# Layer 0's first norm moves to GpSimd, and its experts start with 36 slots of the first 52 tiles while the last 12 tiles are routed among them

**Trace summary.** One profiled execution on the slowest core, in us unless ns is written; L12 is line 12 of the kernel. 1 busy time (PEld: TensorE's weight loads), 2 busy tenths in 40 slices (PEclk: granted clock), 3 DMA queues, 4 the chain that ended last, 5 costly groups with the idle time before them and its releaser, 6 DMA issues. The chain is left out here.

```text
span 987.5 us, 28464 instructions
## 1 busy us (share of the span) xinstructions
PE 808.6 (82%) x9490; PEld 669.7 (68%) x9490; DVE 637.2 (65%) x2166; ACT 576.6 (58%) x1341; POOL 518.2 (52%) x645
## 2 busy tenths in 40 slices
PE   2799999999999415999994478878858989869997
PEld 1577777777777315999983255555637868759996
DVE  5688889888889352444463499999844555325554
ACT  2698889889887203666663377777756631113332
POOL 5012166566574763444445777777101635716777
PEclk9999999999999557999997699999979989969999
DMA  7011122122125533444333233333140213244441
GB/s 221 23 35 35 29 61 61 56 63 62 57 69 179 161 88 95 131 130 133 138 107 90 64 79 80 83 80 77 32 146 23 104 57 120 107 133 146 137 124 53
DMA packets 73720, 90.58 MB, mean 92 GB/s; under 512 B 24048, under 2 KB 56181, under 8 KB 73104
## 3 DMA queue, kind: packets, MB, share of 16 engines
q1 hardware_dynamic: 53872, 48.91, 17.0%
q0 software_dynamic: 17152, 39.36, 12.0%
q10 hardware_dynamic: 2592, 0.95, 0.5%
HBM read 50.47 MB, written 35.01 MB: 87 GB/s over the span
## 5 line engine op out<-in xcount | busy, mean ns | idle before, releaser
L1184 POOL DMA_INDIRECT f_rows_in<-f_xn_all,f_pos_i x128 | 124.9, 976 | 48.4 <-issue 37.9
L787 POOL DMA_INDIRECT a_got<-f_rows_out,f_pos_i x128 | 123.0, 961 | 42.2 <-issue 35.7
L1582 POOL DMA_INDIRECT out<-f1e_y,f1e_ids x72 | 76.4, 1062 | 43.8 <-DVE f1e_y L1641 27.1
L1184 POOL DMA_INDIRECT f_rows_in<-f1r_xn_all,f_pos_i x64 | 61.4, 960 | 72.0 <-DVEq L1251 30.7
L1590 POOL DMA_DIRECT2D f_rows_out<-f0e_y x80 | 43.9, 548 | 87.4 <-DVE f0e_y L1644 69.8
L394 DVE TENSOR_REDUCE a_mx<-a_ps_s 128x16 f32<-128x1024 f32 x64 | 77.7, 1214 | 14.3 <-PE a_ps_s L617 14.2
L630 PE MATMUL a_ps_t<-ident,a_pr 128*128 128x128 f32 x512 | 77.5, 288 | 10.9 <-ACT a_both L565 5.0
L1694 ACT ACTIVATE f0e_hT<-f0e_ps_h,f0e_w 128x256 f32<-128x256 f32 (+1 forms) x160 | 63.7, 449 | 38.4 <-PE f0e_ps_h L1724 38.4
L1644 DVE TENSOR_TENSOR f0e_y<-f0e_ps_y,f0e_w 128x256 f32<-128x256 f32 (+1 forms) x80 | 31.8, 397 | 80.0 <-PE f0e_ps_y L1734 80.0
L533 ACT ACTIVATE a_prT<-a_ps_t 128x512 f32<-128x512 f32 x128 | 69.5, 594 | 18.2 <-PE a_ps_t L630 18.2
L630 PEld LDWEIGHTS a_ps_t<-ident,a_pr 128*128 128x128 f32 x512 | 56.9, 144 | 33.9 <-ACT a_pr L526 21.4
(11 more groups left out here) (302 smaller groups left out, 2000.5 us busy)
## 6 DMA issues: line engine op xcount, KB each, us to landing
f1e_x<-f_rows_in SPq DMA_DIRECT2D x32, 272.0 KB, 2.8
f0e_x<-f_rows_in SPq DMA_DIRECT2D x64, 128.0 KB, 2.0
f_rows_out<-f0e_y POOLq DMA_DIRECT2D x64, 128.0 KB, 2.0
f_w<-in_f_w SPq DMA_DIRECT2D x16, 257.0 KB
x_sb<-in_x SPq DMA_DIRECT2D x4, 1024.0 KB, 6.4
ctxT<-in_ctxT SPq DMA_DIRECT2D x32, 128.0 KB, 5.6
a_kx<-a_kb SPq DMA_DIRECT2D x128, 32.0 KB
a_ctxT<-in_ctxT SPq DMA_DIRECT2D x32, 128.0 KB
```

Source lines behind the costliest of these rows:

```text
L787: pool.indirect_dma_start(got[:, n, k, :], None, N.rows_out[0:N.most, :], bass.IndirectOffsetOnAxis(ap=N.pos_i[:, k, t:t + 1], axis=0)).th ...
L1184: pool.indirect_dma_start(N.rows_in, bass.IndirectOffsetOnAxis(ap=N.pos_i[:, k, t:t + 1], axis=0), self.xn_all[:, t, :], None).then_inc(se ...
L1582: pool.indirect_dma_start(rows_of_out, bass.IndirectOffsetOnAxis(ap=ids[:, n, u:u + 1], axis=0), y[:, n, u, :], None, bounds_check=B * S - ...
```

**Starting point.**

- median of 3 runs: 988.64 us (985.39 to 990.04)
- the profiled execution: 989.01 us, span 987.5 us
- TensorE matmul: 808.6 us busy, 82%
- TensorE weight load: 669.7 us, 68%
- VectorE: 637.2 us, 65%
- ScalarE: 576.6 us, 58%
- GpSimd: 518.2 us, 52%
- mean granted TensorE clock: 0.932

**Task.**

```python
x = x + _L0_xattn_ref(_layernorm(x), ctx_1024, ctx_1024, mask, ...)   # 16 heads of 8, causal
x = x + _L0_ffn_ref(_layernorm(x), Wr, br, W1, b1, W2, b2)            # 16 experts, top 2
x = x + _L1_xattn_ref(_layernorm(x), ctx_1024, ...)                   # 2 heads of 64
x = x + _L1_ffn_ref(_layernorm(x), ...)                               # 8 experts, top 1, and a shared one

def _L0_ffn_ref(x, Wr, br, W1, b1, W2, b2):
    probs = softmax(xt @ Wr + br)
    w, idx = top_k(probs, 2)
    w = w / sum(w)
    h = gelu(einsum('td,edh->teh', xt, W1) + b1)      # 128 -> 256
    o = einsum('teh,eho->teo', h, W2) + b2            # 256 -> 128
    return xt + einsum('teo,te->to', o, comb)         # comb holds w at idx
```

**Patch.** The first norm's 64 tiles go from ScalarE (two activations per group) to GpSimd (two tensor_scalars), ahead of the bias that GpSimd already adds there. The attention phase places only 14 of the 16 groups of four tiles and sends only tiles 0 to 51; from the counts after tile 51 VectorE makes the table of the first 36 slots, whole blocks of 256 rows. The phase of the experts is written out without a loop: slots 0 to 35 run by the early table, and between them, in the engines' program order, the last norm, logits, ranks and positions are made, 24 sends leave between the stores, and the table of the other 44 slots is made. Stores go to fixed rows of `rows_out`, so the positions for the second attention are worked out anew, in 24 steps on VectorE, where there were 6 before. `choose` and `places` handle both choices in one instruction each.

```diff
+EARLY = 52
+KNOWN = 36
 def layer0_attention(...):
-    CHUNKS = [8] * 6 + [4] * 4
+    CHUNKS = [8] * 6 + [4] * 2
-    LAST = NG + LATE
+    LAST = NG
         # GpSimd
+            def norm(G):
+                if G == TILES // X_CHUNKS // 2:
+                    pool.wait_ge(DEV.ready, 1)
+                pool.wait_ge(xk_done, G)
+                for u in range(2):
+                    t = 2 * G + u
+                    pool.tensor_scalar(xn[:, u, :], x_sb[:, t, :], R.mean[:, t:t + 1], R.rstd[:, t:t + 1],
+                                       ALU.subtract, ALU.mult).then_inc(xn_ready, 1)
                 if within(i + 2, NG):
+                    norm(i + 2)
                     bias(i + 2)
-            for t in range(sent, TILES):
-                K.send(...)
-            pool.wait_ge(K.sent, 16 * TILES * N.top)
+                if i == NG:
+                    tiles = EARLY - sent
+            pool.wait_ge(K.sent, 16 * EARLY * N.top)
         # VectorE
+                if i == NG:
+                    K.early_slots(dve)
+                    dve.sem_inc(slots_done, 1)
+                        if c == EARLY_CHUNK:
+                            K.early_pairs(dve)
-            K.starts(dve)
-            K.slots_by_partition(dve)
-            K.outs_by_partition(dve)
-            dve.sem_inc(slots_done, 1)
             dve.wait_ge(table_ready, 1)
-            K.keep_slots(dve, ps_s[0:1, 0, 0:3 * P])
+            K.keep_early(dve, ps_s[0:1, 0, 0:2 * P])
         # ScalarE
-                if within(i + 2, NG):
-                    norm(i + 2)
...
+    def early_slots(self, dve):
+        ends, found, at = self.ends[:, 0:E], self.found[:, 0:E], pair[:, 0:1]
+        a = self.cumulated(dve, 1)
+        step(dve.tensor_scalar(ends, a[:, 0, :], 2.0, None, ALU.mult), ...)
+        step(..., dve.tensor_scalar(found, ends, self.place[:, 0:1], None, ALU.is_le))
+        step(dve.tensor_reduce(at, found, AX.X, ALU.add))
+        step(dve.scalar_tensor_tensor(found, self.segment[:, 0:E], at, self.offset[:, 0:E], ALU.is_equal, ALU.mult))
+        step(dve.tensor_reduce(used[:, 2:3], found, AX.X, ALU.add))
+        step(dve.tensor_tensor(pair[:, 1:2], used[:, 2:3], self.place_row[:, :], ALU.add))
...
+def late_routing_and_experts(nc, A, R, N, K):
+    PAIRED, KNOWN_BODIES, ALL = N.pairs // NB, KNOWN // NB, NS // NB
+    LAST_CHUNKS = (56, 60)
+    SENT_FIRST = 4
+    FIRST_SUM = 28
+    PART, FIRST_PART = 16, 21
         # the queue's loads
+            for i in range(ALL):
+                if i == KNOWN_BODIES:
+                    sp.wait_ge(slots_kept, 2)
+                    sp.wait_ge(K.cleared, 16 * E)
+                    sp.wait_ge(K.sent, 16 * (TILES - EARLY) * N.top)
+                body(i)
         # GpSimd
+            clear_stale(pool, R)
+            pool.tensor_scalar(K.var[:, :], K.mv[:, :, 1], EPS, None, ALU.add).then_inc(inverse_link, 1)
...
+            for n in range(SENT_FIRST):
+                send(n)
+            for J in range(NS):
+                store(J)
+                if SENT_FIRST + J < (TILES - EARLY) * N.top:
+                    send(SENT_FIRST + J)
+                if FIRST_SUM <= J < FIRST_SUM + GROUPS:
+                    add_norm(J - FIRST_SUM)
         # VectorE, between two slots
+            def late(J):
+                if J == 1:
+                    K.positions(dve, rank_ps, 0, LAST_CHUNKS[0], CHUNK)
+                if J == 4:
+                    last_logits()
+                if J == 5:
+                    K.choose(dve, LAST_CHUNKS[1], CHUNK)
+                if J == 7:
+                    K.positions(dve, rank_ps, 1, LAST_CHUNKS[1], CHUNK)
+                if J == 8:
+                    K.blocks_of(dve)
+                if J == 10:
+                    K.total = K.cumulated(dve, K.groups)
+                if J == 12:
+                    K.starts(dve, K.total)
+                if J == 14:
+                    K.segments(dve)
+                if J == 15:
+                    K.slots_by_partition(dve)
+                    dve.sem_inc(slots_done, 1)
+                if J == 16:
+                    K.shifts(dve)
+                if J == 19:
+                    dve.wait_ge(table_ready, 1)
+                    K.keep_slots(...)
+                if FIRST_PART <= J < FIRST_PART + 3 * PARTS:
+                    move((J - FIRST_PART) // 3, (J - FIRST_PART) % 3)
...
+            def move(part, step):            # 128 x (16 x 48) elements, PARTS = 8
+                if step == 0:
+                    dve.tensor_tensor(passed_bounds[:, :, :], at, over(K.bounds), ALU.is_ge)
+                if step == 1:
+                    dve.tensor_tensor(passed_bounds[:, :, :], passed_bounds[:, :, :], over(K.turns), ALU.mult)
+                if step == 2:
+                    dve.tensor_reduce(moved[:, rows], passed_bounds[:, :, :], AX.X, ALU.add)
         # VectorE, the order of one slot: add of the result, copy of the weights, late(J)
+                        dve.tensor_tensor(y[:, l, 0:u, :], results, bias, ALU.add).then_inc(y_ready, 1)
+                    if within(J + LEAD, NS):
+                        weights(J + LEAD, (n + LEAD) % NB, e[n])
+                    late(J)
         # TensorE: late(J) stands between the first and the second matmuls of a slot
+                if J == 0:
+                    K.rank_matmuls(pe, rank_ps, 0, CHUNK)
+                if J == 2:    # four transposes of the last norm
+                if J == 4:    # logits of the last four tiles
+                if J == 6:
+                    K.rank_matmuls(pe, rank_ps, 1, CHUNK)
+                if J == 17:   # the table of slots, turned
...
```

More of the change, by code:

```diff
@@ L297, in _ @@
             sp.wait_ge(zeros_made, 1)
-            K.clear_tails(sp, R.zeros[:, :, :], N.experts // 2)
+            K.clear_spare(sp, R.zeros[:, :, :])
+            sp.wait_ge(K.cleared, 16)
+            sp.wait_ge(K.ew_loaded, 16 * K.loads)
         @block.gpsimd
@@ L1091, in __init__ @@
         if not final:
[L1092 to L1096, removed]
+            self.rows_out = nc.dram_tensor(f"{tag}_rows_out", (self.pairs * SLOT + self.singles * P, C), F32, kind="Internal").ap()
+            self.pos_out = sb("pos_out", [P, top, TILES], I32)
         self.w = sb("w", [P, experts, width])
@@ L1128, in __init__ @@
[L1128 to L1132, removed]
@@ new lines, in __init__ @@
+        self.segment, self.ends, self.offset, self.found = (sb(n, [P, G * E + 1]) for n in ("segment", "ends", "offset", "found"))
+        self.slot_p, self.place, self.place_row = (sb(n, [P, 1]) for n in ("slot_p", "place", "place_row"))
+        self.used, self.by_partition = sb("used", [P, 4]), sb("by_partition", [P, 2])
+        if not N.final:
+            self.bounds, self.turns = sb("bounds", [P, E, 3]), sb("turns", [P, E, 3])
+        self.ew_loaded, self.ws_loaded = sem("ew_loaded"), sem("ws_loaded")
@@ L1161, in blank_rows, with clear_spare, clear_tails @@
                 queue.dma_start(N.rows_in[bass.ds(row, P), :], blank[:, 0, :]).then_inc(self.cleared, 16)
-    def clear_tails(self, sp, blank, last):
+    def clear_spare(self, sp, blank):
         N = self.N
-        clears = N.experts + 1
         sp.dma_start(N.rows_in[N.spare:, :].rearrange("(p u) c -> p u c", p=P), blank).then_inc(self.cleared, 16)
[L1168 to L1173, removed]
+    def clear_tails(self, sp, blank):
+        self.clear_spare(sp, blank)
+        sp.wait_ge(self.tail_ready, 1)
+        self.blank_rows(sp, mybir.EngineType.SP, blank, 0, self.N.experts)
+        sp.wait_ge(self.cleared, 16 * (self.N.experts + 1))
         sp.wait_ge(self.ew_loaded, 16 * self.loads)
@@ L1229, in choose @@
         step(dve, dve.tensor_copy(self.index_f[:, 0:n, :], self.index[:, 0:n, 0:N.top]))
-        step(dve, *[dve.tensor_tensor(N.hit[:, k, tiles, :], self.over_tiles(self.e_f[:, :], n),
-                                      self.index_f[:, 0:n, k:k + 1].broadcast_to([P, n, N.experts]), ALU.is_equal) for k in range(N.top)])
+        numbers = self.e_f[:, :].rearrange("p (k t e) -> p k t e", k=1, t=1).broadcast_to([P, N.top, n, N.experts])
+        found = self.index_f[:, 0:n, :].rearrange("p t (k a) -> p k t a", a=1).broadcast_to([P, N.top, n, N.experts])
+        step(dve, dve.tensor_tensor(N.hit[:, :, tiles, :], numbers, found, ALU.is_equal))
         if N.top == 2:
@@ L1246, in places @@
         step, N, tiles = self.step, self.N, slice(first, first + n)
[L1247 to L1250, removed]
+        ranks = self.rank[:, 0:n, :].rearrange("p (a t) e -> p a t e", a=1).broadcast_to([P, N.top, n, N.experts])
+        step(dve, dve.tensor_tensor(self.prod[:, :, 0:n, :], N.hit[:, :, tiles, :], ranks, ALU.mult))
+        step(dve, dve.tensor_reduce(N.pos[:, :, tiles], self.prod[:, :, 0:n, :], AX.X, ALU.add))
+        step(dve, dve.tensor_copy(N.pos_i[:, :, tiles], N.pos[:, :, tiles]))
         dve.sem_inc(self.routed, 1)
@@ L1256, in positions, with cumulated @@
         self.places(dve, c, first, n)
```

(200 more changed lines are left out.)

320 lines of the change are left out of this document (174 added, 146 removed).

**After the run.** The kernel now needs 3.6% less time.

The changed kernel takes 954.1 us (951.49 to 955.21, 4 runs) against 989.34 us before (985.39 to 990.28, 4 runs). The ratio is 0.9643, with a 95% interval from 0.9608 to 0.9677. The profiled executions span 987.5 us before and 949.8 us after; that of after is the shortest of its four.

A forecast was written before the change was run, and what follows sets the result against it. TensorE was taken to bound the attention to about 325 us, GpSimd's sends alone to 378 us, then TensorE the experts. 988.6 - 35 (sends) - 3 (norm) + 4 (stalls) = 954.6 us; predicted 954, 8 in 10 between 944 and 967 us.

The forecast's parts named there:

- the count of the sends: End of attention: GpSimd has 18 sends of 1.26 us left at 317.11 us; experts begin near 343 us, 35 us earlier.
- VectorE's early table: End of attention: a dozen small VectorE steps, said to fit beside GpSimd's remaining sends.
- the sum: Whole kernel: 988.6 - 35 - 3 + 4 = 954.6 us.
- the norm's move: Attention: ScalarE loses 64 norms of 490 ns, GpSimd has room for them; counted as 3 us gained.
- 4 us of stalls in the experts: Experts' slots: routing, new positions and 24 sends added between slots, counted as 4 us lost.
- The strongest way to the other side: Experts: VectorE's late work blocks TensorE in full, adding 42 us, kernel about 996 us; slower at all given 0.02.

**Why the prediction was right, and where some of its steps were not.**

**The main cause** is that twelve tiles left GpSimd's chain of sends. Before, GpSimd sent all 64 tiles ahead of the experts, two indirect DMAs each, 1.26 us apart at the end, and while the last of them went out TensorE was all but idle, 6.5 us busy between 330 and 375 us; the experts could only start behind them. After, 52 tiles go ahead, and the other 24 sends leave between the stores of the experts' first slots, where GpSimd had time (28.0 of 60 us busy before). The last send ahead of the experts starts at 338.94 us instead of 374.38 us and the first load leaves at 343.35 us instead of 378.54, 35.2 us sooner. With the norm left on ScalarE, so that only the split and the fused steps remained, the kernel took 0.9639 of the time before (951.48 against 985.81 us); the whole change has 0.9643 (954.1 against 989.34 us). The gain lies behind the attention: from the same step of GpSimd at 316 us, just ahead of the final sends, to the first load it is 62.2 us before and 26.8 us after.

**Right: the count of the sends.** The prediction took from the trace of before that 18 sends were left at 317 us, put the last one's end near 340 us and the first load near 343 us. They came at 339.9 and 343.35 us. It also held that VectorE's early table, of the first 36 slots, fits beside these sends; it was ready at 332.6 us. (It read the end of the experts before as near 526 us; the trace has 529.60 us. No term of the sum used it.)

**Wrong: the norm's move was given 3 us.** The prediction let ScalarE's freed time shorten the attention, because TensorE waited about 10 us for ScalarE ahead of its transposes. That step failed. The sends behind the same inverse (GpSimd's step from a variance to the factors of a norm) began at 317.11 us before and 317.32 us after, and with the move alone the kernel took 984.46 us against 985.81 us, a ratio of 1.0006 (0.9978 to 1.0033). The pace of the attention did not move: eight tiles take 36.3 us before and after, with TensorE 97.6 and 97.1 us busy in the 100 us from 130 to 230 us. ScalarE's 25 us mostly became waiting: 16.2 us instead of 6.3 us for GpSimd's inverse, and 19.1 us instead of 10.4 us ahead of its copies of TensorE's transposes. The inverse itself hardly comes later: between 140 and 240 us it starts 0.2 us after VectorE's statistics before, and 0.2 or 0.3 us after them now; ScalarE only gets there sooner. TensorE's idle time ahead of its transposes, on which the prediction had put the gain, stayed: 10.8 us before, 12.0 us after.

**Right in size, wrong in kind: 4 us of stalls in the experts.** The prediction let the late steps on VectorE and GpSimd stall TensorE for 4 us. The experts' stretch, from the first transpose to the last matmul, did grow by 3.5 us, from 148.90 to 152.45 us, but hardly by such stalls. With VectorE's 24 steps of the new positions left out, 22.8 us of work, the stretch was 152.53 us. What the rows show in its place is TensorE's own late work: transposes, logits, two rank counts and the table make 2.9 us of matmuls between the slots, with 0.9 us of waits. TensorE was busy 146.5 of the 148.9 us before and had no room for them; on VectorE, 0.95 us a slot beside 0.9 us of its other work in slots of 2.0 us, the added steps cost none. That the rows add up to the 3.5 us is read from the trace; no run took these matmuls away. The 3.5 us are also not known to better than about 1 us: with the move alone the unchanged experts took 150.00 us, and three traces of the new ones with 52 tiles ahead have 152.45 to 152.9 us.

**The strongest way to the other side did not happen:** VectorE's late work in program order, 42 us by the prediction, stalled TensorE only once by the trace, for 0.7 us ahead of the second rank count.

**The end of the sum.** By the traces the first layer became 32.6 us shorter (35.15 us, less 3.55 us in the experts, plus 1.04 us between them and the second attention), which would be 956.7 us from a median of 989.34 us; the median is 954.1 us. The remaining 2.6 us lie inside the interval (32.0 to 38.8 us of gain) and in a part that the change hardly touches and that took between 429.0 and 434.4 us in the five traces in which the second attention gathered its own rows. So the predicted 954 us met the median partly by luck: the 3 us of the norm were missing, and a part of that size came from elsewhere. What the fused `choose` and `places` are worth by themselves was not tried; the time won behind the inverse at 316 us is accounted for by 24 sends, GpSimd's last inverse and one wait for positions.

**How far it goes.** With 48 tiles ahead instead of 52 the experts began 8.5 us sooner, but their stretch grew by another 6.0 us, since GpSimd's 32 sends among the slots ended later than slot 32 wanted its rows (TensorE waited 3.94 us for them): 949.74 us, a ratio of 0.9624 (0.9600 to 0.9649), which can't be told from the 0.9643 (0.9608 to 0.9677) of the change.

**What to carry to other kernels.**

Where one engine works off a chain alone while the rest wait, count what of the chain the next stage needs first, and let the remainder run beside that stage; the gain is the number of instructions taken out times their spacing, here 24 sends of 1.26 us and some 5 us of waits among them, as long as no second chain is close behind. Eight sends more moved out of the chain gained 8.5 us ahead of the experts and lost 6.0 us among them. Before taking work off an engine in a stage that another engine fills, ask whether the pace would change: here ScalarE lost 25 us of work, got most of it back as waiting, and eight tiles still took 36.3 us. Work added between the steps of a bound engine was free on another engine while its sum per step, about 1.8 us on VectorE, stayed below the step of 2.0 us; on the bound engine, TensorE, 2.9 us of added matmuls went with 3.5 us of longer stretch.

**What the runs showed of the hardware that was not expected.**

An elementwise instruction on GpSimd with two scalars per partition was dear here: the norm of 128x128 took 800 ns, more than the add of 128x256 beside it (729 ns), and 1.6 times ScalarE's 490 ns. VectorE's tensor_scalar of the same form in the second attention took 361 ns; its group in the kernel before, 500 to 990 us (two forms, both 128x128, in place and not):

```profile
L825 DVE TENSOR_SCALAR a_xn<-x_sb,a_mv,a_rstd 128x128 f32 (+1 forms) x64 | 19.6, 361 | 1.7 <-PE a_xk L978 1.7
```

The Trainium skill, GPSIMD Engine Reference, section "Engine selection", calls GpSimd roughly line-rate for one input and about two times slower than VectorE for two; here the one-input form was 2.2 times slower (800 against 361 ns), so the measurement differs from that entry.

Gathers in which all 128 partitions read the same row were slow in the one run that had them. With every position 0 an indirect DMA of the second attention landed 12.0 us after its issue (median), against 2.6 us with scattered rows, and the queue that carries the indirect DMAs kept the 16 engines busy for 27.0% of the span against 12.2%, for the same 39.36 MB. From the first to the last norm the second attention took 216 us there and 161 us in the changed kernel. A kernel that leaves out its indices in an experiment should keep them spread. DMA issues of the run with all positions 0, and of the changed kernel (last column: us to landing):

```profile
a_got<-f_rows_out,f_pos_out POOLq DMA_INDIRECT x128, 12.0
```

```profile
a_got<-f_rows_out,f_pos_out POOLq DMA_INDIRECT x128, 2.6
```
